# Attention maxima scheduled 12 tiles ahead instead of 16, and the next context requested earlier

**Profile.** One profiled execution on the slowest core, in us unless ns is written; L12 is line 12 of the kernel. 1 busy time (PEld: TensorE's weight loads), 2 busy tenths in 40 slices (PEclk: granted clock), 3 DMA queues, 4 the chain that ended last, 5 costly groups with the idle time before them and its releaser, 6 DMA issues. The chain is left out here.

```text
span 776.6 us, 17756 instructions
## 1 busy us (share of the span) xinstructions
PE 719.6 (93%) x6106; PEld 566.2 (73%) x6107; DVE 456.4 (59%) x941; ACT 296.2 (38%) x508; POOL 356.5 (46%) x414
## 2 busy tenths in 40 slices
PE   1688999999899877899999999999999999999998
PEld 1344455555455446798899999999999999989986
DVE  6789888888799773855433333333333333466445
ACT  3736777777677743212222222222222212222121
POOL 4234636636699433616524566375253700075120
PEclk9999999999999998999999999999999999999999
DMA  9945556556998875304426688488565722166241
GB/s 315 234 95 156 161 113 168 151 106 183 279 244 246 250 217 176 123 28 191 163 95 180 198 251 250 148 263 255 165 209 165 227 81 68 42 187 194 95 123 55
DMA packets 115332, 133.00 MB, mean 171 GB/s; under 512 B 6960, under 2 KB 87344, under 8 KB 115280
## 3 DMA queue, kind: packets, MB, share of 16 engines
q1 hardware_dynamic: 90144, 72.12, 32.2%
q0 software_dynamic: 25136, 60.17, 25.4%
HBM read 82.98 MB, written 49.02 MB: 170 GB/s over the span
## 5 line engine op out<-in xcount | busy, mean ns | idle before, releaser
L692 DVE TENSOR_REDUCE maxes<-ps_max 128x2 f32<-128x512 f32 x224 | 148.2, 684 | 19.0 <-PE ps_max L975 16.9
L622 ACT ACTIVATE probs<-ps_score 128x1024 f32<-128x1024 f32 x128 | 130.9, 1025 | 51.3 <-PE ps_score L988 50.9
L1845 PE MATMUL ps_c<-w_high,x_high 128*128 x312 | 104.0, 333 | 0.0
L1807 PE MATMUL ps_c<-xt_high,shared_high 128*128 128x256 f32 x352 | 101.2, 287 | 1.4 <-DVE xt_low L1621 1.4
L1845 PE MATMUL ps_c<-w_high,x_low 128*128 x312 | 100.6, 322 | 0.0
L1845 PE MATMUL ps_c<-w_low,x_high 128*128 x312 | 100.3, 321 | 0.0
L1807 PE MATMUL ps_c<-xt_high,shared_low 128*128 128x256 f32 x352 | 100.2, 285 | 0.0
L1807 PE MATMUL ps_c<-xt_low,shared_high 128*128 128x256 f32 x352 | 100.2, 285 | 0.0
L1182 POOL TENSOR_TENSOR w_low<-stage,w_high 128x704 fp32r<-128x704 f32 (+2 forms) x64 | 85.8, 1364 | 26.7 <-DMA w_high<-in_L_ffn_w_gate_dram 26.2
L1650 DVE TENSOR_TENSOR hidden<-ps_c,gated 128x352 f32<-128x352 f32 x39 | 20.5, 525 | 127.0 <-ACT gated L1569 127.0
L975 PE MATMUL ps_max<-k_stack,q_stack 96*32 96x256 bf16 (+1 forms) x1096 | 90.2, 276 | 2.4 <-DVE maxes L692 2.3
(11 more groups left out here) (197 smaller groups left out, 1376.6 us busy)
## 6 DMA issues: line engine op xcount, KB each, us to landing
q_stack<-q_scr SPq DMA_DIRECT2D x14, 768.0 KB, 6.0
x_sorted<-zero SPq DMA_DIRECT2D x8, 1280.0 KB, 12.4
x_in<-x_sorted SPq DMA_DIRECT2D x39, 256.0 KB, 2.9
y_sorted<-to_sort SPq DMA_DIRECT2D x39, 256.0 KB, 2.4
stage<-in_L_ffn_w_gate_dram POOLq DMA_DIRECT2D x8, 704.0 KB, 5.1
stage<-in_L_ffn_w_up_dram POOLq DMA_DIRECT2D x8, 704.0 KB, 5.2
w_high<-in_L_ffn_w_gate_dram POOLq DMA_DIRECT2D x8, 704.0 KB, 5.8
w_high<-in_L_ffn_w_up_dram POOLq DMA_DIRECT2D x8, 704.0 KB, 7.1
```

The lines of the kernel that those rows point to most:

```text
L622: nc.scalar.activation(probs[:, k % 2, tc], ps_score[:, tc], ACT.Exp, scale=SCALE).then_inc(exp_done, 1)
L692: nc.vector.tensor_reduce(maxes[:, k // HALF, st, h:h + 2], ps_max[:, pair], AX_X, ALU.max).then_inc(max_taken, 1)
L1807: last = nc.tensor.matmul(bank[:, half * PAIR:(half + 1) * PAIR], w_part[:, col:col + P], x_part[:, e], start=(e == 0 and k == 0), stop=(e ...
L1845: last = nc.tensor.matmul(bank[:, 0:HID], x_part[:, c], w_part(P, cols), start=(c == 0 and k == 0), stop=(c == EC - 1 and k == 2))
```

**Old kernel.**

- time, median of 3 runs: 780.59 us (780.52 to 780.81)
- the profiled execution: time, span: 778.39 us, 776.6 us
- busy in the span: PE, DVE, ACT, POOL: 719.6, 456.4, 296.2, 356.5 us
- maxima of batch 0 in front of the first slot: first reduction starts at 26.28 us
- first slot's score: 47.09 us
- last slot's exponential starts: 276.67 us
- first chunk of the shared expert (L1807) starts: 301.93 us

**Task.**

```python
qh = layernorm(x).reshape(B, S, KV, G, D).transpose(0, 2, 3, 1, 4)   # KV=8, G=4, D=16
kh = vh = ctx.reshape(B, S, KV, D).transpose(0, 2, 1, 3)
scores = einsum('bkgsd,bktd->bkgst', qh, kh) / sqrt(D)
x = x + (softmax(scores, axis=-1) @ vh)                              # reshaped to B, S, E
x = x + moe_ffn(layernorm(x))
```

**Change tried.** The lead of the maxima goes from 16 tiles to 12 (`AHEAD`). Twelve tiles of batch 0 are computed in front of the first slot. In each turn, slots 0 to 3 take tiles 12 to 15 of the turn's own batch, and slots 4 to 15 take tiles 0 to 11 of the next. The last turn thus has four maximum tiles in its slots 0 to 3. The jobs move: `max_b` from slot 0 to 4, `max_a` from 8 to 12, `key` from 4 to 5, `out_a0` and `out_a1` one slot later. On SyncE the request for the context of batch b+2 is issued in front of `send_max`, no longer behind it. On VectorE `split_max` follows right behind the reduction that completes a half, in front of the slot's jobs.

```diff
--- before.py
+++ after.py
@@ -122,16 +122,18 @@
 CLEARED_IN = {B - 2: (0, 1), B - 1: (2, 3, 4, 5, 6, 7)}
 
 JOBS = (
-    (0, "max_b", 0),
     (1, "query_0", 2),
     (3, "query_1", 2),
-    (4, "key", 2),
+    (4, "max_b", 0),
+    (5, "key", 2),
     (6, "out_b0", -1),
     (7, "out_b1", -1),
-    (8, "max_a", 1),
-    (12, "out_a0", 0),
-    (13, "out_a1", 0),
+    (12, "max_a", 1),
+    (13, "out_a0", 0),
+    (14, "out_a1", 0),
 )
+
+AHEAD = 12
 
 LATE_TILE, LAST_LATE_TILE = 4, 8
 FIRST_JOBS = (("key", 0), ("query_0", 0), ("query_1", 0), ("query_0", 1), ("query_1", 1), ("key", 1))
@@ -151,6 +153,17 @@
         if s == slot and 0 <= n + away < B:
             return job, away
     return None, 0
+
+
+def max_at(slot):
+
+    tile = (slot + AHEAD) % (2 * KV)
+    return (0 if slot < 2 * KV - AHEAD else 1), tile // ST, tile % ST
+
+
+def max_number(b, k, st, pair):
+
+    return 2 * (2 * KV * b + ST * k + st - AHEAD) + pair
 
 
 def tiling_behind(slot, n):
@@ -387,12 +400,13 @@
                     send_max(0, 0, 0)
 
             def turn(b, n):
-                send_max(b, n, 1)
                 if n + 2 < B:
 
                     sp.wait_ge(job_done["key"], b + 1)
                     sp.wait_ge(v_ready, b + 1)
                     sp.dma_start(ctx_cur[:, n % 2], ctx_dram[bass.ds(b + 2, 1)].rearrange("o p t e -> p (o t) e")).then_inc(ctx_loaded[n % 2], 16)
+                send_max(b, n, 1)
+                if n + 2 < B:
                     write_parts(b + 2, n + 2)
                     read_stack(b + 2, n + 2, 0)
                 if n + 1 < B:
@@ -686,8 +700,7 @@
 
             def take_max(b, n, k, st, pairs=(0, 1)):
                 for pair in pairs:
-                    i = 32 * (b - 1) + 4 * k + 2 * st + pair
-                    dve.wait_ge(max_scored, i + 1)
+                    dve.wait_ge(max_scored, max_number(b, k, st, pair) + 1)
                     h = G * (k % HALF) + 2 * pair
                     nc.vector.tensor_reduce(maxes[:, k // HALF, st, h:h + 2], ps_max[:, pair], AX_X, ALU.max).then_inc(max_taken, 1)
 
@@ -699,9 +712,9 @@
             def split_max(b, n, half):
 
                 if n == 0:
-                    dve.wait_ge(first_taken, ST * HALF * (half + 1))
-                else:
-                    dve.wait_ge(max_taken, 32 * (b - 1) + 16 * half + 16)
+                    dve.wait_ge(first_taken, (ST * HALF, AHEAD)[half])
+                if n >= 1 or half == 1:
+                    dve.wait_ge(max_taken, max_number(b, HALF * (half + 1), 0, 0))
                 if half == 1:
                     dve.wait_ge(job_done["max_a"], b + 1)
                 elif n >= 1:
@@ -788,7 +801,7 @@
                     else:
                         step.then_inc(middle_rstd, 1)
 
-            for k in range(KV):
+            for k in range(AHEAD // ST):
                 for st in range(ST):
                     take_first_max(k, st)
                     middle_statistics(ST * k + st)
@@ -796,7 +809,7 @@
                     split_max(0, 0, 0)
                 if k == HALF:
                     max_to_rows(0, 0, 0)
-            split_max(0, 0, 1)
+            middle_statistics(RSQRT_STEPS)
 
             def bn_stats_2(t):
 
@@ -870,20 +883,19 @@
                 for k in range(KV):
                     for tc in range(ST):
                         slot = 2 * k + tc
-                        if n + 1 < B:
-                            take_max(b + 1, n + 1, k, tc)
-                            job(slot, b, n, False)
-                            job(slot - 1, b, n, True)
-                        else:
-
+                        away, max_k, st = max_at(slot)
+                        if n + away < B:
+                            take_max(b + away, n + away, max_k, st)
+                            if (max_k, st) in ((HALF - 1, ST - 1), (KV - 1, ST - 1)):
+                                split_max(b + away, n + away, max_k // HALF)
+                        job(slot, b, n, False)
+                        if n == B - 1:
                             router_beside(slot)
-                            job(slot - 1, b, n, None)
+                        job(slot - 1, b, n, True)
                         if n == 0:
                             late_statistics(2 * k + tc)
                         if n == B - 2 and 1 <= 2 * k + tc <= STATS_BEFORE:
                             bn_stats_2(2 * k + tc - 1)
-                    if n + 1 < B and k % HALF == HALF - 1:
-                        split_max(b + 1, n + 1, k // HALF)
                 if n == 0:
                     scaled_step(RSQRT_STEPS, LAST_LATE_TILE, NT).then_inc(late_rstd, 1)
 
@@ -966,10 +978,11 @@
 
                 if st == 0 and k % HALF == 0 and 0 in pairs:
                     pe.wait_ge(stack_ready[k // HALF], 32 * b)
+                if n == 0 and (k, st) == (AHEAD // ST, 0) and 0 in pairs:
+                    pe.wait_ge(first_stack[3], 32)
                 for pair in pairs:
-                    i, ni = 32 * (b - 1) + 4 * k + 2 * st + pair, 32 * (n - 1) + 4 * k + 2 * st + pair
-                    if ni >= 2:
-                        pe.wait_ge(max_taken, i - 1)
+                    if max_number(n, k, st, pair) >= 2:
+                        pe.wait_ge(max_taken, max_number(b, k, st, pair) - 1)
                     for j in range(2):
                         for strip in tiling:
                             last = nc.tensor.matmul(ps_max[strip, pair, j], q_stack[0:ROWS, n % 2, G * k + 2 * pair + j, st * P + strip.start:st * P + strip.stop],
@@ -1026,7 +1039,7 @@
                     bank_free("key", 0)
                     do_job("max_a", 0, 0)
 
-            pe.wait_ge(first_taken, ST * KV)
+            pe.wait_ge(first_taken, AHEAD)
             bank_free("key", 1)
 
             def router_turn(t):
@@ -1076,16 +1089,17 @@
                         slot = 2 * k + tc
                         before = tiling_behind(slot - 1, n) if slot or n == 0 else tiling_behind(2 * KV - 1, n - 1)
                         score(b, n, k, tc, before)
-                        if n + 1 < B:
-                            score_for_max(b + 1, n + 1, k, tc, (0,), before)
-                        else:
-                            router_beside(2 * k + tc)
+                        away, max_k, st = max_at(slot)
+                        if n + away < B:
+                            score_for_max(b + away, n + away, max_k, st, (0,), before)
+                        if n == B - 1:
+                            router_beside(slot)
                         if k >= 1:
                             weigh(b, n, k - 1, tc)
                         elif n >= 1:
                             weigh(b - 1, n - 1, KV - 1, tc)
-                        if n + 1 < B:
-                            score_for_max(b + 1, n + 1, k, tc, (1,), tiling_behind(slot, n))
+                        if n + away < B:
+                            score_for_max(b + away, n + away, max_k, st, (1,), tiling_behind(slot, n))
                         job(2 * k + tc, b, n)
 
             each_batch(pe, turn)
```

**Estimate beforehand.** VectorE was taken to bound attention before the first slot, and TensorE, nearly always busy, between the slots. The terms -4.9 - 2.5 - 1.5 + 4.0 + 1.2 = -3.7 us gave 776.9 us, range 773.6 to 780.6.

**Effect.** The edit cost 1.9% of the run time.

The changed kernel takes 795.85 us (median of 5 runs, 792.97 to 797.38) where the kernel before takes 780.81 us (5 runs, 780.52 to 781.81): 1.0187 times as long, 95% interval 1.0171 to 1.0204. The profiled execution took 792.97 us, span 791.2 us; the span grew by 14.6 us.

The account below looks back on a forecast made before the run.

Parts of the forecast that it names:

- Ahead of the first slot: Attention, before the first slot: four of 16 tiles leave, at 1.19 to 1.22 us each, all on the path; -4.9 us.
- The late context: Attention: TensorE's single wait for a late context transfer should vanish, its request going out earlier, its job one slot later; -2.5 us.
- The waits for the split maxima: Attention: five waits, 2.5 us in all, shrink to perhaps 1 us, the split standing before the slot's jobs; -1.5 us.
- Four tiles in the last turn: Last turn, slots 0 to 3: VectorE, already full, gets four more pairs of reductions, partly fitting its slack; +4.0 us.
- The bank handed on in five slots in a row: Slots 3 to 7: the jobs' bank passes through ScalarE and VectorE each time; +1.2 us allowed over the turns.
- The feed-forward layer carries the change to the end: Feed-forward layer: should carry the gain to the end unchanged, as TensorE has no gaps there to absorb it.
- The strongest way to the other side: Maxima's rows land late behind weight transfers: 1 us at each of eight half-turns plus the last turn's stall, 785 us.

**Why the prediction was wrong.**

The prediction was a gain of 3.7 us, to 776.9 us; the kernel became 15.0 us slower, 795.85 us. **The main cause is the jump back of the loop of turns 1 to 4, and the prediction had no term for it.** Four maximum tiles ahead of the loop are 16 matmuls and 16 weight loads; without them the loop begins 32 instructions earlier in TensorE's stream. At the one jump back TensorE then had to fetch its instructions again: gaps of 3.31 and 4.20 us, 43 block fetches in place of 34, and a granted clock of 0.50 and 0.61 behind them. Turns 2 and 3 together are 10.4 us longer than before. With 16 tiny matmuls put ahead of the loop, in a stretch where TensorE idles anyway, the changed kernel's turns 2 and 3 came back to 28.49 and 28.59 us and the median fell from 795.85 to 787.79 us; with 112 of them the kernel before itself took 790.70 us, with turn 2 at 36.60 us. So the stall is shown to come from the place of the loop, in both directions, and not from the maxima's order.

The fetches themselves show it too. In the trace of the kernel before none begins between 132.5 and 200.5 us, the whole second pass of the loop; in the changed kernel they begin at 130.7, 135.9 and 139.9 us, behind the jump, and go on all through that pass.

How the place decides it fits one count. From one branch back to the next TensorE runs 1652 instructions in the trace of the kernel before and 1616 in that of the changed one, 6.5 and 6.3 blocks of 256. Where the loop begins was counted in the compiled programs; the table gives it as instructions behind the place where the changed kernel's loop begins.

| | loop begins | body | blocks touched | fetches | turns 2 and 3, us |
|---|---|---|---|---|---|
| changed kernel | 0 | 1616 | 8 | 43 | 67.33 |
| kernel before | +32 | 1652 | 7 | 34 | 56.97 |
| changed, 16 tiny matmuls | +32 | 1616 | 7 | 34 | 57.08 |
| changed, 48 tiny matmuls | +96 | 1616 | 7 | 34 | 57.08 |
| before, 80 tiny matmuls | +192 | 1652 | 8 | 43 | 63.38 |
| before, 112 tiny matmuls | +256 | 1652 | 8 | 43 | 67.55 |

The first and the last row are one block apart, and both tear the same score after its fourth matmul. A block boundary can be put there, some 12 instructions behind the place 0, and the blocks touched follow from it. With 80 tiny matmuls six of ten runs were nevertheless as fast as the kernel before; there only some 40 instructions of the eighth block are run ahead of the branch, against 67 in the changed kernel and 103 with 112. The boundary is inferred, not seen, and that the 40 instructions explain the six runs was not tested.

The Trainium skill's page "Runtime: NRT & Kernel Launch", section "Instruction fetch mechanics", says that TensorE's instruction memory is a first-in-first-out buffer of 128 KiB, refilled in blocks of 16 KiB or 256 instructions, and that a jump to something outside the window must first fetch it. The trace agrees on the block (packets of 16,384 bytes) and on the stall. Its figures give room for 8 blocks, an estimate from that page. The same section speaks of a window of two pages for a jump; here TensorE jumped back over more than six blocks without a gap, and the measurement decides.

Point by point, by the turns' lengths:

- **Ahead of the first slot, -4.9 us forecast.** The first exponential came 3.92 us earlier. The step was right but for one thing: the first score then waited 2.07 us for the rows of the maxima, whose transfer had been hidden behind the four tiles. With 48 tiny matmuls this wait was 3.81 us.
- **The late context, -2.5 us forecast.** This step failed. That wait is gone, but turn 5 is 1.85 us longer. In its place TensorE waits 3.65 us until VectorE has read the query out of the jobs' bank. VectorE waits there for GpSimd, which began the queries' parts 8.6 us into the turn, against 7.3 us before: in both kernels it first spends 6.6 us issuing transfers of weights, behind the last output's work, and the job of that output now stands one slot later. The context was never the only thing that was late. In the kernel before VectorE read that bank until 201.95 us, 1.5 us into the wait of 2.46 us, so that at most 1.0 us of it could be gained.
- **The waits for the split maxima, -1.5 us forecast.** This step failed: they grew from 2.5 us in 5 waits to 3.9 us in 3, and turn 6 became 2.17 us longer. The first split of that turn lies beside one subtraction of GpSimd in the kernel before, and its two operations take 0.51 and 0.19 us; in the changed kernel it lies beside two in a row, and they take 0.80 and 1.60 us. In all five traces of the changed order they end within 0.1 us of the ends of GpSimd's two subtractions. TensorE waits 1.91 us for them, and behind that wait the granted clock is 0.53 and 0.62 from 242 to 246 us, where in turn 6 of the kernel before it stays at 1.00 from 224 to 236 us; slot 5 takes 3.01 us in place of 1.79. That VectorE's work ahead of the split makes it late was refuted for slot 4: with the 16 tiny matmuls and the six statistics moved away from it, slot 4 took 4.69 us against 4.50. That GpSimd holds VectorE up is read from coincidences, but from many. Of the 256 such operations in the eight traces, 63 took over 0.25 us; each of these lay beside a GpSimd instruction, and 58 ended within 0.1 us of the end of one. None of the 155 with no GpSimd instruction beside them took that long; 38 lay beside one and were not slowed. Taking the subtraction away was tried on the wrong piece, so it isn't shown by removal. The Trainium skill's page "SBUF — State Buffer", section "SBUF: two separate sides", says that the two engines share one pair of ports as an exclusive lock held for a whole instruction, taken on VectorE's side by an operation in a two-port mode or with two inputs in SBUF. The second operation of the split has two such inputs, and its ends agree; by which case the first one, with a single input, would need the lock, no run here shows.
- **Four tiles in the last turn, +4.0 us forecast.** Measured +4.46 us. The step was right: VectorE was busy for 11.6 of the 12 us from 262 to 274 us.
- **The bank handed on in five slots in a row, +1.2 us forecast.** Turns 0, 1 and 4, which are free of the stall and of the long waits of turns 5 and 6, sum to +0.32 us. What it cost in turns 5 and 6 was not separated.
- **The feed-forward layer carries the change to the end.** It did in the profiled execution: 474.67 us before, 474.02 us after. In one padded run it did not, as told below.
- **The strongest way to the other side, rows that land late, 785 us.** Such waits were 2.3 us in two places, 2.07 us of it ahead of the first slot (2.2 to 4.1 us there in the padded runs). That was not what made the kernel slow.

Without the stall, with the 16 tiny matmuls, the change still loses: 787.79 us against 779.99 us, 1.0101 [1.0070, 1.0132]. In that trace the last exponential is 4.37 us late: -4.14 us ahead of the first slot, +2.01, +1.91 and +4.43 us in turns 5 to 7, +0.16 us in the others. The rest came in the feed-forward part, which took 478.59 us there and 474.0 us in the execution with 48, and what sets it is open.

**What to carry to other kernels.**

Count the instructions ahead of a hardware loop as part of its cost: here a body of 1616 instructions on TensorE lost 10 us at its one jump back because 32 instructions were left out ahead of it. When a change makes a kernel slower at a loop's edge, look for idle time that waits for nothing, in the middle of a group of matmuls, and for a higher count of instruction fetches, and move the loop with idle instructions before judging the schedule. A wait that ended last hides the next one, and a small VectorE operation that TensorE waits for should not stand beside GpSimd's long ones.

**What the runs showed of the hardware.**

- A loop body of 1652 or 1616 instructions on TensorE was run again without a fetch (34 in all) or with nine more (43), by its place in the stream. With them turns 2 and 3 together were 6.4, 10.4 and 10.6 us longer in three traces.
- About a quarter of such a stall's cost came behind its gaps: of the 10.4 us of the changed kernel 7.5 us are the gaps, and after them the granted clock was 0.50 and then 0.61 over stretches of 4 us.
- With the loop at a place in between (80 tiny matmuls), the same program took 777.57 to 779.93 us in six runs and 785.95 to 789.65 us in four.
- Two VectorE operations on 128 by 32 elements took 0.18 and 0.19 us alone and up to 1.42 and 3.00 us beside GpSimd's subtractions.
- Waits far shorter than the stall had the half clock behind them too: 0.53 and 0.62 over two stretches of 2 us after a wait of 1.91 us.
